# Gathers that wait for tiles, twelve tiles in three products, and a fold on GpSimd: a CIN tower on eight cores

**Profiler page.** One profiled execution on the slowest core, in us unless ns is written; L12 is line 12 of the kernel. 1 busy time (PEld: TensorE's weight loads), 2 busy tenths in 40 slices (PEclk: granted clock), 3 DMA queues, 4 the chain that ended last, 5 costly groups with the idle time before them and its releaser, 6 DMA issues. The chain is left out here.

```text
span 286.8 us, 5067 instructions; the slowest of 8 cores (283.6 to 286.8 us)
## 1 busy us (share of the span) xinstructions
PE 278.0 (97%) x1322; PEld 224.9 (78%) x1322; DVE 252.0 (88%) x807; ACT 228.3 (80%) x783; POOL 230.1 (80%) x214
## 2 busy tenths in 40 slices
PE   8598999999999999999999999999999999999996
PEld 8564668788788888878888888878888888888885
DVE  5698468896998999999999889999988898889882
ACT  3527845898996989898888888888998888888822
POOL 4688800389979899999999999889899999999920
PEclk9999999999999999999999999999999999999999
DMA  6946016500000000000400000000000000000000
GB/s 143 256 138 183 3 32 209 140 0 2 0 2 1 2 0 1 1 2 8 181 2 2 0 0 5 1 0 0 3 1 0 0 3 1 0 0 2 2 0 0
DMA packets 4562, 9.53 MB, mean 33 GB/s; under 512 B 1251, under 2 KB 2341, under 8 KB 4534
## 3 DMA queue, kind: packets, MB, share of 16 engines
q1 hardware_dynamic: 3782, 8.98, 11.0%
q0 software_dynamic: 608, 0.16, 0.6%
q10 hardware_dynamic: 144, 0.08, 0.1%
HBM read 9.22 MB, written 0.00 MB: 32 GB/s over the span
## 5 line engine op out<-in xcount | busy, mean ns | idle before, releaser
L321 POOL TENSOR_TENSOR ARENA<-ARENA 128x512 f32<-128x512 f32 x188 | 199.8, 1092 | 16.9 <-ACT ARENA L473 12.1
L473 ACT ACTIVATE ARENA<-bank,emb 128x128 f32<-128x128 f32 x636 | 179.6, 383 | 20.5 <-PE bank L910 17.8
L717 DVE SCALAR_TENSOR_TENSOR ARENA<-bank,emb,ARENA 128x128 f32<-128x128 f32 x518 | 149.6, 346 | 3.7 <-PE bank L910 1.6
L908 PE MATMUL bank<-WH,PH 128*128 128x512 f32 x320 | 125.8, 393 | 0.5 <-DVE ARENA L717 0.5
L910 PE MATMUL bank<-WH,PL 128*128 128x512 f32 x320 | 123.5, 386 | 0.0
L909 PE MATMUL bank<-WL,PH 128*128 128x512 f32 x320 | 122.8, 384 | 0.0
L908 PEld LDWEIGHTS bank<-WH,PH 128*128 128x128 f32 x320 | 60.1, 188 | 14.2 <-DVE ARENA L717 1.7
L910 PEld LDWEIGHTS bank<-WH,PL 128*128 128x128 f32 x320 | 60.0, 188 | 12.3
L909 PEld LDWEIGHTS bank<-WL,PH 128*128 128x128 f32 x320 | 60.2, 188 | 11.0
L304 POOL DMA_INDIRECT emb<-in_tbl,idx x19 | 26.4, 1387 | 9.2 <-issue 4.6
L717 DVE SCALAR_TENSOR_TENSOR ARENA<-bank,emb,ZERO 128x128 f32<-128x128 f32 x64 | 19.5, 348 | 8.9 <-PE bank L910 8.8
(11 more groups left out here) (104 smaller groups left out, 172.4 us busy)
## 6 DMA issues: line engine op xcount, KB each, us to landing
ARENA<-in_w SPq DMA_DIRECT2D x8, 624.0 KB, 4.6
ARENA<-in_near SPq DMA_DIRECT2D x4, 256.0 KB
ARENA<-in_wt SPq DMA_DIRECT2D x1, 768.0 KB
ARENA<-in_wt SPq DMA_DIRECT2D x1, 512.0 KB
ARENA<-in_near SPq DMA_DIRECT2D x1, 320.0 KB
ARENA<-in_w0a SPq DMA_DIRECT2D x1, 320.0 KB
ARENA<-in_w0b SPq DMA_DIRECT2D x1, 320.0 KB
emb<-in_tbl,idx POOLq DMA_INDIRECT x19
```

Of the source, the lines that this page charges most:

```text
L321: return nc.gpsimd.tensor_tensor(dst, one, two, ALU.add)
L473: ins = nc.scalar.activation(V[:, v % NV, O * i:O * i + O], U[place(g) % NRING][:, O * i:O * i + O], ACT.Copy, scale=X[:, m, u % D:u % D + 1])
L717: nc.vector.scalar_tensor_tensor(dst, U[place(g) % NRING][:, O * i:O * i + O], X[:, m, u % D:u % D + 1], ZERO[:] if fresh else accD[:, u % ...
L908: nc.tensor.matmul(dst, PH[:, k, d, :], WH[:, k, cols], start=True, stop=False)
```

**Timings so far.**

| | before |
|---|---|
| time, median of 3 runs (lowest to highest) | 288.72 us (288.38 to 290.11) |
| profiled execution, its own time | 288.93 us |
| its span on the slowest core (all cores) | 286.8 us (283.6 to 286.8) |
| granted TensorE clock, by core | 0.994 to 1.0 |
| busy share: PE, DVE, ACT, POOL | 97%, 88%, 80%, 80% |
| first product of layer 1 on PE | at 52.41 us |
| DVE busy in 20 to 30, 30 to 40, 40 to 50 us | 8.95, 4.96, 8.46 us |
| gathers on POOL (L304) | 19, mean 1,387 ns; the last issued at 35.06 us |

**Computes.**

```python
e = jnp.stack([tbl_0[ids[:, 0]], ..., tbl_38[ids[:, 38]]], axis=1)   # b, 39, 16
prev = x = e
for k in range(3):
    h = prev.shape[1]                                   # 39, 128, 128
    z = jnp.einsum('bmd,bhd->bdmh', x, prev).reshape(b, D, m * h)
    t = jnp.einsum('bdc,co->bdo', z, ws[k]) + bs[k]     # o = 128
    t = jnp.transpose(t, (0, 2, 1))
    t = t / jnp.sqrt(jnp.sum(t * t, axis=(-2, -1), keepdims=True))
    logit.append(t)
    prev = t
z = jnp.sum(jnp.concatenate(logit, axis=1), axis=-1)
h = jnp.maximum(jnp.concatenate([z, dense_ctx], axis=1) @ W_top1 + b_top1, 0.0)
h = jnp.maximum(h @ W_top2 + b_top2, 0.0)
y = h @ W_top3
```

**Patch.** The third chunk has three gathered fields instead of four, and the fourth gathered field is a chunk of its own after the looked-up ones; the blocks are cut anew (80 rows in the first, 126 or 127 in the others). `SPLIT` is 4 instead of 5, so 12 tiles instead of 8 are contracted in three fp32r products. GpSimd adds the halves of the first two blocks' weights after the fifth gather; VectorE adds the rest after the single-field chunk. From the eighth gather on, each gather waits until a given number of tiles has been turned or used. The loads of the other five blocks' weights wait for the first three gathers. The last chunk's product and the splitting of layer 1's weights stand at other places in VectorE's list.

```diff
-ORDER = LOOKED_UP[:8] + GATHERED[:4] + LOOKED_UP[8:] + GATHERED[4:]
+ORDER = LOOKED_UP[:8] + GATHERED[:3] + LOOKED_UP[8:] + GATHERED[3:]
-SIZE = [4, 4, 4, 4, 4, 4, 5, 4, 3, 3]
+SIZE = [4, 4, 3, 4, 4, 4, 1, 5, 4, 3, 3]
-STARTS = [0, 96, 216, 336, 462, 588, 710]
-ENDS = [*STARTS[1:6], 712, len(PAIRS)]
+STARTS = [0, 80, 206, 332, 458, 584, 707]
+ENDS = [*STARTS[1:6], 708, len(PAIRS)]
-SPLIT = 5
+SPLIT = 4
+HELD = 3
+AFTER_TURN = {7: 1, 8: 3, 12: 5, 13: 7, 14: 9, 15: 10, 16: 11, 17: 12, 18: 13}
+AFTER_USE = {9: 1, 10: 2, 11: 3}
...
+            sp.wait_ge(gathered[0], 16 * SIZE[FAR[0]])
             for dst, src in ((W0A, a["w0a"]), (W0B, a["w0b"])):
                 sp.dma_start(dst[:, FOLD1 * O:], src[:, FOLD1 * O:]).then_inc(w0_in, 16)
...
             for n, c in enumerate(FAR):
-                if n == 1:
-                    pool.wait_ge(picked, 2)
                 for f in range(FIRST[c], FIRST[c] + SIZE[c]):
+                    if k == HELD:
+                        pool.wait_ge(picked, 2)
+                    if k == HELD + 2:
+                        pool.wait_ge(w0_first, 32)
+                        cols = slice(0, FOLD1 * O)
+                        nc.gpsimd.tensor_tensor(W0A[:, cols], W0A[:, cols], W0B[:, cols],
+                                                ALU.add).then_inc(w0_folded, 1)
+                    if k in AFTER_TURN:
+                        pool.wait_ge(z_turned, AFTER_TURN[k])
+                    if k in AFTER_USE:
+                        pool.wait_ge(z_used, AFTER_USE[k])
                     nc.gpsimd.indirect_dma_start(
...
-            def fold_w0(n0, n1):
-                cols = slice(n0 * O, n1 * O)
-                nc.vector.tensor_tensor(W0A[:, cols], W0A[:, cols], W0B[:, cols], ALU.add).then_inc(w0_folded, 1)
+            def fold_rest():
+                cols = slice(FOLD1 * O, NBLK * O)
+                nc.vector.tensor_tensor(W0A[:, cols], W0A[:, cols], W0B[:, cols], ALU.add).then_inc(w0_rest, 1)
...
             products(2)
-            dve.wait_ge(w0_first, 32)
-            fold_w0(0, FOLD1)
             pick_masked(2)
...
             products(5)
+            products(6)
             dve.wait_ge(w0_in, 32)
-            fold_w0(FOLD1, NBLK)
-            products(6)
+            fold_rest()
+            products(7)
...
-            products(7)
             products(8)
...
             for n in range(SPLIT_TILE, NT * NBLK):
                 z_rest(n)
-                if n - SPLIT_TILE in (0, 3, 6):
-                    weight_low(0, 1 + (n - SPLIT_TILE) // 3)
+                if n == SPLIT_TILE + 1:
+                    products(10)
+                if n in (18, 21, 24):
+                    weight_low(0, (n - 15) // 3)
...
-                if n in (0, FOLD1 * NT):
-                    pe.wait_ge(w0_folded, 1 if n == 0 else 2)
+                if n == 0:
+                    pe.wait_ge(w0_folded, 1)
+                if n == FOLD1 * NT:
+                    pe.wait_ge(w0_rest, 1)
```

More of the change, by code:

```diff
@@ L215, in cin_tower @@
         picked, masked, x_ready = sem("picked"), sem("masked"), sem("x_ready")
+        w0_rest = sem("w0_rest")
         w0_folded, w0h_ready, w0l_ready = sem("w0_folded"), sem("w0h_ready"), sem("w0l_ready")
@@ L419, in _ @@
                     if n == 10:
-                        act.wait_ge(w0_folded, 2)
+                        act.wait_ge(w0_rest, 1)
                         nc.scalar.copy(W0H, W0_SPLIT).then_inc(w0h_ready, 1)
@@ L556, in pick_sum @@
                 dve.wait_ge(masked, g + 1)
-                f = t if t < 8 else t + 4
+                f = t if t < 8 else t + SIZE[2]
                 nc.vector.reduce_sum(X[:, f:f + len(TBANKS[g]), :],
```

**Predicted.** VectorE was to set the pace until about 20 us, then TensorE, also in the main loop after layer 0. Gains of 0.7 + 0.64 less 0.2, about 1.1 us of 288.7, gave 287.5 us, range 286.0 to 289.2.

**After the run.** Slower: a run takes 0.87% more time than it did.

The changed kernel takes 291.44 us (median of 20 runs, 290.69 to 292.46) against 288.71 us before (20 runs): the ratio is 1.0087, 95% interval 1.0069 to 1.0105. It is slower by 2.7 us, outside the predicted range of 286.0 to 289.2 us. The profiled execution took 291.91 us; its span on the slowest core, core 2, is 289.9 us.

What follows compares the result with a forecast made beforehand.

Steps and rivals of the forecast that it cites:

- 0.7 us ahead of the second block: Before block two, VectorE loses the 0.42 us fold to GpSimd and gets smaller third and later chunks: 0.7 us less.
- 0.64 us from four tiles in three products: TensorE, layer 0: four tiles change from plain fp32 to three fp32r products, pitch 1.30 to 1.14 us: 0.64 us less.
- 0.2 us given back: Layer 0's end: four more VectorE remainders, 2.8 us; VectorE and TensorE finish nearly together, perhaps 0.2 us lost.
- the strongest way to the other side: Held gathers land some 2 us later, VectorE stands at the last product before the remainders, TensorE waits: 290 us.
- GpSimd has the time for the fold: Ahead of block two: GpSimd can take VectorE's 0.42 us fold, as it is needed only at the first contraction.

**Why the prediction was wrong.**

The prediction said that the change would take about 1.1 us off 288.7: 0.7 us ahead of the second block, 0.64 us from four tiles in three products, less 0.2 us given back where VectorE gets more work. Measured was 291.44 us, 2.7 us more than before.

**The step that failed is the 0.2 us given back.** By it VectorE and TensorE were to finish layer 0 nearly together. The prediction noted that the last chunk's product now stands between the second and third remainder (the low part of a tile, which VectorE makes and the tile's three products need), so that a late gather holds up tiles that it did not touch before; it named this as the strongest way to the other side, to 290 us, and left it outside its range. In place of 0.2 us, that place in the list cost 4.55 us: with the product three remainders later and all else as it was, the kernel took 286.89 us. The gather also landed later after its issue than before, which the 0.2 us had no room for. The change moved the splitting of layer 1's first weights ahead of that product, and the end of that split releases the next 624 KB load. On the slowest core the load moved from 36 to 39 us, just behind the last gather's issue at 35.71 us, and VectorE could start at 39.39 us: 3.68 us after the issue, 1.34 us before the change. With the load alone held until the gathers had landed the gap was 1.40 us and the kernel took 288.94 us.

**The main cause is the place of the last product in VectorE's list.** VectorE does its list in order, waited 3.31 us for the gather, and the next remainders, which depend on nothing of it, stood behind; TensorE stood still for 2.85 us. Before, VectorE waited 3.02 us for the same gather, ahead of all remainders, and from 30 us to the loop of layer 1 TensorE lost no more than 0.15 us at a wait, since its first three-product tile came only at 44.55 us; with twelve such tiles the first comes at 36.78 us. TensorE before, on its slowest core:

```profile
44.55 0.48 PE L805 MATMUL bank<-PH 124*128 124x512 f32 x1
```

With the product three remainders later, and the load and the gathers as they were, the kernel took 286.89 us, 4.55 us less than the changed kernel and 0.71% under the one before (0.43 to 0.99%). The late load makes the wait longer (2.5 us of the time), but costs next to nothing where the product is asked for later; with the load out of the way and the product left in place, 2.05 us were still lost against the later place.

**The clock added to the damage, and was not in the sum.** After the standstill TensorE's granted clock was 0.50 from 44 to 50 us on the slowest core, that is 1.2 GHz, and tiles came at a pitch of 2.13 us instead of 1.14. The Trainium skill's "TensorE: Matmul & The Clock Gate", section "What's actually happening", says that the low clock is the default and that activity lifts it; the trace agrees in that the clock fell behind the standstill and rose again while TensorE worked. With fourteen products of zeros in the wait, and the gather as late as ever, the granted clock was 1.00 in all 24 executions on the four cores that can be compared (the other four of that chip ran near 0.97 whatever the kernel), and the stretch from the last product to the loop of layer 1 took 13.3 us on three of them and 14.0 us on the fourth, where the changed kernel needs up to 16.2 us: 2.9 us on its slowest core. In the kernel's time the clock is worth less, and only roughly known: the slowest of these four cores had a median span of 288.05 us with the zeros and 288.75 us in the changed kernel, on another chip. Six such products were too few: the clock still fell on three cores, and the time was 291.58 us.

**The reason given for a late gather was the wrong one.** The prediction's way to 290 us had the gathers land late because they are held (from the eighth on, each waits until given tiles are turned or used). Without the holds the last gather went out at about the same time and the kernel took 292.03 us. In both kernels a gather whose issue begins behind the start of a long product of VectorE (1.96 to 2.61 us) takes 2.2 to 3.0 us on the slowest core instead of 0.95 us, and ends 0.8 us behind that product (the last but one of the changed kernel at 34.34 us, the product at 33.52 us). That fits an issue that is held up until the product ends; no run tried it.

**The two gains.** The pitch of the new three-product tiles was 1.13 to 1.14 us against 1.30 us, as forecast. The 0.7 us ahead of the second block came in full only on some cores: from VectorE's first masked product (its first step on the looked-up fields) to the first transposes of that block the changed kernel takes 9.9 us on three cores, which is 0.7 us less than the 10.60 us of four cores before, and 10.4 to 10.7 us on the other five. The difference lies in the second and third product together, and the fold that went to GpSimd stands beside them. VectorE and GpSimd on the slowest core, and then on core 7 (L584 is `products`, both in one line with the form of the first; L312 is the fold):

```profile
10.75 2.12 DVE L584 TENSOR_TENSOR ARENA<-emb 128x512 f32<-128x512 f32 x2
10.96 0.73 POOL L312 TENSOR_TENSOR ARENA<-ARENA 128x256 f32<-128x256 f32 x1
```

```profile
10.35 1.31 DVE L584 TENSOR_TENSOR ARENA<-emb 128x512 f32<-128x512 f32 x2
11.29 0.95 POOL L312 TENSOR_TENSOR ARENA<-ARENA 128x256 f32<-128x256 f32 x1 [0.89 <-DMA ARENA<-in_w0b]
```

In the seven profiles of kernels with this fold, the two products take 1.31 us on all 20 cores on which the fold starts at least 0.60 us after the first of them, and 1.68 to 2.12 us on all 36 on which it starts sooner; before, with a larger third chunk, they took 1.56 us. The prediction said that GpSimd has the time for the fold; it left out that an early fold goes with 0.4 to 0.8 us more on VectorE. No run moved the fold, so this is read from the traces alone.

With the last product later the gain is 1.8 us, more than the sum. Part of it lies in cores that lost time before. The other four cores of the profile before took 11.85 to 11.98 us for the stretch just named. On cores 0 and 3 the granted clock was 0.50 from 16 to 18 us, behind standstills of 2.80 and 2.69 us, and the first block took 6.9 us instead of 5.7; on cores 5 and 7 VectorE waited 1.28 and 1.21 us for the third chunk's gathers. In the later profiles the first block takes 5.2 us on every core. Besides, the first masked product starts at 7.1 to 8.5 us on all cores of all the later profiles, where cores 0 to 3 of the profile before had 8.75 to 9.76 us; taking out the new wait of the weight loads did not undo this, and there is only one profile of before, so what brings it stays open.

**What to carry to other kernels.**

Before an operation that waits for a transfer is put at a new place in an engine's list, look at what stands behind it and who needs that, and put it as late as its own user allows. When work moves forward, follow its semaphore: here an earlier split released a large load onto the queues at the moment at which a small gather was wanted. And price a standstill of TensorE with the slow tiles that may follow, not by its length alone; on eight cores, the slowest one sets the time. Work given to an idle engine is not free if it slows the one beside it: look at both in the trace.

**What the runs showed of the hardware that was not expected.**

- A gather of 128 rows of 64 bytes that took 1.34 us before, and 1.40 us with the load held back, from the end of its issue to its use took 3.68 us with a 624 KB load beside it. The Trainium skill's "DMA: Bandwidth & Descriptors", section "Queues, rings and completion order", says that each DMA engine takes turns between its queues, a whole packet at a time; by that a small transfer shares its turns with the load. The delay measured here is 2.3 us; the turns themselves no run shows.
- Products of zeros kept the granted clock at 1.00: fourteen of them (3.29 us) on all four cores compared, while after six (1.50 us) and a further standstill of 1.6 to 2.6 us it fell on three cores of eight.
- The length of the standstill alone does not tell whether the clock falls. With layer 2's load held back it fell on a core that stood still for 1.60 and then 0.57 us and stayed at 1.00 on one with 1.64 and 0.55 us; without the holds it stayed at 1.00 on a core with 2.33 and 0.56 us.
- A lowered clock shows in the core list as 0.994 or 0.988 over the whole span; that small a change went with 3.5 to 5 us of a core's span (284.7 against 288.2 and 289.7 us), the standstill ahead of it included.
